# Layer 0 up to its routing as one block with one fixed order of stages

**Profile.** One profiled execution on the slowest core, in us unless ns is written; L12 is line 12 of the kernel. 1 busy time (PEld: TensorE's weight loads), 2 busy tenths in 40 slices (PEclk: granted clock), 3 DMA queues, 4 the chain that ended last, 5 costly groups with the idle time before them and its releaser, 6 DMA issues. The chain is left out here.

```text
span 1827.4 us, 27013 instructions
## 1 busy us (share of the span) xinstructions
PE 1337.8 (73%) x8169; PEld 802.9 (44%) x8248; DVE 1118.6 (61%) x3113; ACT 953.5 (52%) x1385; POOL 348.8 (19%) x379
## 2 busy tenths in 40 slices
PE   4577744329768785799999999998999779666651
PEld 3355534228768753233333333333333357455541
DVE  2656565015545577688888878887888848522112
ACT  2333311103222374788888778887888637433320
POOL 0000011752335183100000000000000000535433
PEclk9888875659879887999999999999999979867775
DMA  6600000112222246222222221222120040112222
GB/s 195 202 0 0 0 12 8 63 53 70 59 58 70 57 144 169 34 38 35 38 38 36 33 40 31 37 35 43 28 37 17 4 139 9 52 42 62 69 55 62
DMA packets 115843, 99.47 MB, mean 54 GB/s; under 512 B 10818, under 2 KB 93216, under 8 KB 115680
## 3 DMA queue, kind: packets, MB, share of 16 engines
q1 hardware_dynamic: 98906, 76.22, 17.7%
q0 software_dynamic: 8192, 16.79, 3.2%
q10 hardware_dynamic: 8630, 5.06, 1.1%
HBM read 55.69 MB, written 42.34 MB: 54 GB/s over the span
## 5 line engine op out<-in xcount | busy, mean ns | idle before, releaser
L2157 ACT ACTIVATE probs<-scores_ps 128x1024 f32<-128x1024 f32 x512 | 508.4, 1026 | 116.6 <-PE scores_ps L2177 115.6
L2177 PE MATMUL scores_ps<-q_pack,k_pack 128*128 128x512 bf16 x946 | 279.1, 384 | 50.6 <-ACT probs L2157 20.4
L2194 PE MATMUL pv_ps<-probs,v_pad 128*32 128x512 f32 x2048 | 273.0, 605 | 1.1 <-ACT probs L2157 1.1
L2347 DVE TENSOR_SCALAR_CACHE_REDUCE junk<-sparse_scores,at 128x1024 f32<-128x1024 f32 x192 | 245.6, 1279 | 6.9
L2177 PEld LDWEIGHTS scores_ps<-q_pack,k_pack 128*128 128x128 bf16 x1024 | 72.8, 97 | 330.0 <-ACT probs L2157 170.1
L1152 PE MATMUL up_ps_experts<-x_t_experts,up_weights_now_experts 128*128 128x128 f32 x752 | 112.8, 298 | 96.1 <-DVE up_weights_now_experts L1059 54.6
L1130 ACT ACTIVATE hidden_experts<-pre_experts 128x512 f32<-128x512 f32 x94 | 59.3, 631 | 208.9 <-remote 107.1
L1152 PEld LDWEIGHTS up_ps_experts<-x_t_experts,up_weights_now_experts 128*128 128x128 f32 x752 | 100.1, 208 | 101.7 <-DVE up_weights_now_experts L1059 57.7
L1064 DVE TENSOR_TENSOR pre_experts<-up_ps_experts,weights_t 128x512 f32<-128x512 f32 x94 | 64.6, 687 | 105.3 <-PE up_ps_experts L1152 51.6
L2084 POOL COPY v_pad<-v 128x256 f32 (+1 forms) x16 | 6.2, 399 | 612.6 <-PE pv_ps L2194 612.5
L1159 PE MATMUL down_ps_experts<-weights_t,hidden_experts 128*128 x736 | 103.4, 287 | 0.0
(11 more groups left out here) (382 smaller groups left out, 2462.4 us busy)
## 6 DMA issues: line engine op xcount, KB each, us to landing
q_pack<-q_pieces_dram SPq DMA_DIRECT2D x135, 64.0 KB
k_pack<-k_pieces_dram SPq DMA_DIRECT2D x135, 64.0 KB
expert_rows_dram<-zeros SPq DMA_DIRECT2D x1, 6400.0 KB, 21.3
x_rows_experts<-expert_rows_dram SPq DMA_DIRECT2D x25, 256.0 KB
expert_rows_dram<-y_rows_experts SPq DMA_DIRECT2D x46, 128.0 KB
q_pieces_dram<-q_pieces_prep SPq DMA_DIRECT2D x12, 256.0 KB, 2.7
k_pieces_dram<-k_pieces_prep SPq DMA_DIRECT2D x12, 256.0 KB, 3.9
expert_rows_dram<-zeros SPq DMA_DIRECT2D x1, 2560.0 KB, 28.2
```

The lines of the kernel that those rows point to most:

```text
L2157: act.activation(probs[:, kt % 2, j, :], scores_ps[n % 2][:], ACT.Exp, scale=SCALE1).then_inc(exp_done, 1)
L2177: ins = pe.matmul(scores_ps[n % 2][:, c * 512 : c * 512 + 512], k_pack[group % 2][:, j, kt * P : kt * P + P], q_pack[group % 2][:, j, c * ...
L2194: ins = pe.matmul(pv_ps[32 * j : 32 * j + 32, c, :], v_pad[:, group % 2, kt, j, :], probs[:, kt % 2, j, c * 512 : c * 512 + 512], start=(k ...
L2347: step(dve.tensor_scalar(junk[:], s[:, t, :], at[:, t : t + 1], None, ALU.is_ge, ALU.add, accum_out=count[:, t : t + 1]))
```

**Timings so far.**

| | us |
|---|---|
| median of 3 runs | 1828.12 |
| lowest, highest | 1823.62, 1833.35 |
| profiled execution, its time | 1830.25 |
| its span in the trace | 1827.4 |
| TensorE busy (matmul) | 1337.8, 73% |
| VectorE busy | 1118.6, 61% |
| ScalarE busy | 953.5, 52% |
| GpSimd busy | 348.8, 19% |

**Computes.**

```python
mod = (_silu(L0_c) @ L0_wmod).reshape(4, 6, 1, -1)       # sa, ca, ga, sb, cb, gb for each batch
ga = (2 * (ga >= 0) - 1) * jnp.maximum(jnp.abs(ga), 0.25)   # gb alike
h = _layernorm(x) * (1 + ca) + sa
q, k, v = split(h @ qkv_w.T, 3)
att = softmax(causal(q @ k.T / sqrt(128)))
x = x + ga * ((att @ v) @ out_w.T + out_b)
h = _layernorm(x) * (1 + cb) + sb
probs = softmax(h @ router_w.T)
weights, idx = top_k(probs, 2); weights /= weights.sum() + 1e-9
x = x + gb * sum_k(weights[k] * expert[idx[k]](h))
```

**Modification.**

`setup`, `causal_attention` and `route` of layer 0 become one block, `front`. Each engine walks one text, `FRONT_ORDER`, and does the stages of it that are its own, all four batches unrolled. The key projection is folded into the query side (g = h (Wq' Wk) scale, scores = g h'), the output projection and its gate into the values. Normalisation is done by ScalarE as scale and bias, gates by GpSimd, and all PSUM is one ring of one [128, 1024] slot, for the rows of tiles 4 to 7, and six [128, 512] slots for all else. Weight transposes and the modulation of layer 1 are stages too. Positions are made for each batch, and batches 0 and 1 are scattered inside the block (`sd.0`, `sd.1`).

```diff
-def setup(nc, g, dram):
-def causal_attention(nc, g, rows):
-def route(nc, g, moe, dram, layer):
+FRONT_ORDER = """
+consts ct ctk cex sil fm col fmk row.0 colk wo row.1 rowk.0 wok row.2 rowk.1 st.0 fn rowk.2 ...
+ht.1.1 ce.3 g.1.0 gat.3 gk.0.1 v.0.1 gk.1.0 ex.0.0 sc.0.4 vk.0.1 no.2 nb.3 sc.0.1 mx.0.4 sc.0.2 ...
...
+ce2.1 po.0 vk.2.1 no2.1 vk.3.1 g.3.1 ix.0 sc.2.0 sc.2.1 sc.2.2 gk.3.1 v.3.0 mx.2.0 sd.0 mx.2.2 ...
+pt.2.6.0 ... ex.3.0 sc.2.7 ex.3.1 sd.1 ...
...
+lg.3 wk.15 wt.19 be.3 wt.17 ... po.3 exps h2.3 gates wt.18 wk.18 ix.3 te.3
+"""
+BIG_SCORES, SMALL_SCORES = 1, 6
+WIDE_FROM = 4
+SENT_EARLY = 2
+def front(nc, g, moe, up_nat, down_nat, expert_rows, dram):
...
+        big_ps = [a.ps(f"big_ps{i}", [P, T]) for i in range(BIG_SCORES)]
+        small_ps = [a.ps(f"small_ps{i}", [P, 512]) for i in range(SMALL_SCORES)]
...
+                def fold_queries():
+                    done(pe.matmul(take("fm")[:, 0:P], nat0[:, 0, :], nat0[:, 1, :], start=True, stop=True), "fm")
+                def fold_values():
+                    done(pe.matmul(take("fn")[:, 0:P], nat0[:, 2, :], out_t[:], start=True, stop=True), "fn")
+                def queries(b, h):
+                    done(pe.matmul(take("g", b, h)[:], fold_qk[:], h_t[:, b % 2, half(h)], start=True, stop=True), "g", b, h)
+                def score(b, i):
+                    to, n = take("sc", b, i), (i + 1) * P
+                    for c0 in range(0, n, 512):
+                        ins = pe.matmul(to[:, c0:c1], g_t[:, b % 2, i * P : i * P + P], h_t[:, b % 2, c0:c1], start=True, stop=True)
+                def attend_row(b, i):
+                    for n in range(i + 1):
+                        ins = pe.matmul(to[:, 0:C], probs_t[:, probs_t_ring.at(b, i), n, :], vv[:, b % 2, n, :], start=(n == 0), stop=(n == i))
...
+                def gate_fold(b):
+                    dve.tensor_tensor(fold_gated[:, b], fold_vo[:], ga, ALU.mult).then_inc(folded, 1)
+                def residual(b, i):
+                    step(dve.reciprocal(row_inv[:, one], row_total[:, one]))
+                    keep(dve.scalar_tensor_tensor(out=x, in0=slot_of("pv", b, i)[:, 0:C], scalar=row_inv[:, one], in1=x, op0=ALU.mult, op1=ALU.add), "pv", b, i)
+                    step(dve.bn_stats(stats_b[:, b % 2, i, :], x))
...
+                def normal(b):
+                    for n in range(b * NT, b * NT + NT):
+                        ins = act.activation(moe.h[:, n, :], g.x[:, n, :], ACT.Identity, scale=ln_a.rstd[:, n : n + 1], bias=ln_a.center[:, n : n + 1])
...
+                def send(b):
+                    pool.wait_ge(h2_ready, nth("h2", b))
+                    pool.wait_ge(send_ready, nth("ix", b))
+                    pool.wait_ge(cleared[0], 16)
+                    moe.send_rows(g, pool, b)
...
 def experts0(nc, g, moe, picked):
...
-                moe.send_rows(g, pool, rows_here)
+                for b in range(B):
+                    if b >= SENT_EARLY:
+                        moe.send_rows(g, pool, b)
+                    pool.wait_ge(g.rows_sent[b], 16 * 2 * NT)
+                    pool.sem_inc(rows_here, moe.tiles)
...
-                setup(nc, g, dram)
-                causal_attention(nc, g, rows)
-                moe = Moe(g, a, rows[0], 0)
-                route(nc, g, moe, dram, 0)
+                moe = Moe(a, rows[0])
+                front(nc, g, moe, v, sparse_v, rows, dram)
```

More of the change, by code:

```diff
@@ L602, with __init__ @@
 class Moe:
[L605 to L606 removed]
+    def __init__(self, a, rows):
+        self.tiles, self.slots = rows.tiles, rows.tiles * P
         self.rows = rows.rows
[L609 to L617 removed]
@@ L619, in send_rows @@
[L619 to L632 removed]
+        self.h = a.sb("expert_input", [P, TILES, C])
@@ L634, in loads, with send_rows @@
+        self.tile_expert = a.sb("tile_expert", [P, B * self.tiles + UNROLL], I32)
+        self.b2 = a.sb("down_bias0", [P, E, C])
+    def send_rows(self, g, pool, b):
+        for k in range(2):
+            for n in range(NT):
+                pool.indirect_dma_start(
+                    self.rows, bass.IndirectOffsetOnAxis(ap=g.pick0[:, b, k, n : n + 1], axis=0), self.h[:, b * NT + n, :], None
+                ).then_inc(g.rows_sent[b], 16)
     def loads(self, dram):
-        if self.layer == 0:
-            return [
-                (self.b2[:].rearrange("p e c -> p (e c)"), dram["L0_ffn_expert_b2"].rearrange("e c -> (e c)").partition_broadcast(P)),
-            ]
@@ new lines, with front_rings, turn_probs, keep_turned @@
+TURN_GROUPS = W_SLOTS // 4
+GROUPS_L1 = (W_SLOTS - W_SLOTS_L0) // 4
+GROUPS_UP = E * FC // 4
+WMOD_AT, NAT0_AT = W_SLOTS_L0 - 16, W_SLOTS_L0 - 4
+KEPT_BY_DVE = (0, 4, 8, 12, 16)
+BIG_SCORES, SMALL_SCORES = 1, 6
+WIDE_FROM = 4
+SENT_EARLY = 2
+MOD0_PARTS = (GA, SB, CB, GB)
+def front_rings():
+    big, small, probs, probs_t = Ring(BIG_SCORES), Ring(SMALL_SCORES), Ring(3), Ring(2)
+    def score(b, i):
+        (small if i < WIDE_FROM else big).take("sc", b, i)
+    def turn_probs(b, i, h):
+        small.take("pt", b, i, h)
+    def keep_turned(b, i, h):
+        if h == 0:
+            probs_t.take(b, i)
+    stages = dict(sc=score, pt=turn_probs, pk=keep_turned, ex=lambda b, i: probs.take(b, i))
+    for name in ("ct", "col", "row", "fm", "wo", "fn", "tu", "g", "v", "pv", "tu2", "lg", "po", "wt", "m1"):
+        stages[name] = lambda *at, name=name: small.take(name, *at)
+    walk(FRONT_ORDER, stages)
+    return big, small, probs, probs_t
@@ new lines, in front @@
+def front(nc, g, moe, up_nat, down_nat, expert_rows, dram):
+    nth = Nth(FRONT_ORDER)
+    big, small, probs_ring, probs_t_ring = front_rings()
+    SCALE = float(C) ** -0.5
+    with ExitStack() as ctx:
+        a = Alloc(nc, ctx, "_front")
+        nat0 = g.wt0[:, NAT0_AT : NAT0_AT + 4, :]
+        wmod = g.wt0[:, WMOD_AT:NAT0_AT, :].rearrange("p (l s) c -> p l (s c)", l=2)
+        nat1 = g.mods[1][:].rearrange("p b c -> p (b c)")[:, 0 : (W_SLOTS - W_SLOTS_L0) * P].rearrange("p (n c) -> p n c", c=P)
+        cond = a.sb("cond", [2 * B, C])
+        cond_t = a.sb("cond_t", [P, 2 * B])
+        cond_e = a.sb("cond_e", [P, 2 * B])
+        silu = a.sb("silu", [P, 2 * B])
+        silu_b = a.sb("silu_b", [P, B, P])
+        mod0 = a.sb("mod0", [P, B, 4, C])
+        sign = a.sb("gate_sign", [P, 2, C])
+        cols = a.sb("columns", [P, 4, B])
+        fold_qk = a.sb("fold_qk", [P, P])
+        out_t = a.sb("out_t", [P, P])
+        fold_vo = a.sb("fold_vo", [P, P])
+        fold_gated = a.sb("fold_gated", [P, B, P])
+        out_bias = a.sb("gated_out_bias", [P, B, C])
+        lam_e = a.sb("lam_exp", [P, 1])
+        sig = a.sb("sigmoid_lam", [P, 1])
+        cosig = a.sb("one_minus_sigmoid", [P, 1])
+        ln_a = Norm1(a, "ln0a", g.minus_half)
+        ln_b = Norm1(a, "ln0b", g.minus_half)
+        stats_b = a.sb("stats_b", [P, 2, NT, 6])
+        h_t = a.sb("h_t", [P, 2, T])
+        g_t = a.sb("g_t", [P, 2, T])
+        vv = a.sb("values", [P, 2, NT, C])
+        h2_t = a.sb("h2_t", [P, T])
+        probs = a.sb("probs", [P, 3, T])
+        probs_t = a.sb("probs_t", [P, 2, NT, P])
+        minus_max = a.sb("minus_max", [P, TILES])
+        row_total = a.sb("row_total", [P, TILES])
+        row_inv = a.sb("row_inv", [P, TILES])
+        shifted = a.sb("shifted", [P, TILES * (E + 1)])
+        exps = a.sb("exps", [P, TILES * (E + 1)])
+        code = a.sb("code", [P, NT, E])
+        chosen = a.sb("chosen", [P, 2, NT, E])
+        rank = a.sb("rank", [P, 2, NT])
+        masked = a.sb("masked", [P, NT, E])
+        top = a.sb("top", [P, NT])
+        sel = a.sb("selected", [P, NT, E], BF16)
+        more = a.sb("more", [P, E, NT])
@@ L692, in route @@
-        pos_ps = a.ps("pos_ps", [P, 512])
-        count_ps = a.ps("count_ps", [P, 512])
-        vec = a.sem("vec")
-        const_ready = a.sem("const_ready")
+        tiles = a.sb("tiles", [P, E])
+        ahead = a.sb("ahead", [P, E, E])
+        start = a.sb("start", [P, E])
+        start_row = a.sb("start_row", [P, E])
+        slot = a.sb("slot", [P, NT, E])
+        of_best = a.sb("of_best", [P, 2, NT, E])
+        row = a.sb("row", [P, 2, NT])
+        tile_no = a.sb("tile_no", [P, moe.tiles])
@@ new lines, in front @@
+        begun = a.sb("begun", [P, moe.tiles, E])
+        expert = a.sb("expert", [P, moe.tiles])
+        total = a.sb("total", [P, TILES])
+        share = a.sb("share", [P, TILES])
+        big_ps = [a.ps(f"big_ps{i}", [P, T]) for i in range(BIG_SCORES)]
+        small_ps = [a.ps(f"small_ps{i}", [P, 512]) for i in range(SMALL_SCORES)]
+        vec = a.sem("vec")
+        pool_vec = a.sem("pool_vec")
+        zeroed = a.sem("zeroed")
+        ident_ready = a.sem("ident_ready")
+        consts_ready = a.sem("consts_ready")
@@ new lines, in front @@
+        cond_loaded = a.sem("cond_loaded")
+        first_loaded = a.sem("first_loaded")
+        x_loaded = [a.sem(f"x_loaded{b}") for b in range(B)]
+        wmod1_loaded = a.sem("wmod1_loaded")
```

(314 more changed lines are left out.)

1050 lines of the change are left out of this document (373 added, 677 removed).

**Outcome.** The kernel now needs 7.0% less time.

The changed kernel takes 1699.14 us (median of 8 runs, 1696.2 to 1703.34) against 1827.0 us (8 runs): a ratio of 0.9297, 95% interval 0.9278 to 0.9317, so 127.9 us faster. The profiled execution took 1698.74 us, its span is 1696.2 us.

The account below looks back on a forecast made before the run. TensorE, about 159.5 us of work at 80% busy, was taken to bound the front block. Front end 303 to 224 saves 79, plus 45 behind it, less 8: 116 us, 1828 to 1712 us, range 1662 to 1765.

Parts of the forecast that it names:

- three thin blocks in series: Front until 303 us: three serial blocks keep no engine full; batches, routing and weight transposes should fill each other's waits.
- Block end at 224 us: Front block: ends near 209 us, plus 15 us for slowing by scatters, so 224 instead of 303, 79 us less.
- the work itself at 209 us: Front block before the scatter charge: 159.5 us of TensorE work, 80% busy from about 9 us, ends near 209 us.
- the scatters inside at 15 us for two batches: Front block: scatters of two batches slow its straight-line code too, adding 15 us.
- the scatters starve the engines of code: Expert stage, 311.87 to 401.99 us: engines wait for code absent while GpSimd scatters, 22.5 us a batch.
- 45 us less behind the block, less 8 for tiles lost: Expert stage: two batches' scatters moved forward take 45 us off; some 8 us of tiles finished meanwhile are lost.
- TensorE binds the block, so the folded work counts: Front block: TensorE keeps about 159.5 us, more than counted for any other engine; folding removes 8.2 and 13.3 us.
- The way to a slower kernel, a poor fixed order: Front block starves for code or stalls in its order, ends near 410 us; time 1898 us; slower given 0.03.

**Why the prediction was right in its time and wrong in several of its terms.**

I forecast 1712 us, a gain of 116; it was 1699.1, a gain of 127.9. The main cause is the mixed order: with the same instructions batch after batch, much as in the kernel before, and no early scatters, the kernel took 1808.3 us; with them mixed, 1709.3; with the early scatters too, 1699.1. Of the 127.9 us the order is 88 to 99 (the 11 are layer 1's gates, which the kernel of 1808.3 us makes last), the early scatters 10 (14 by the ratios), and folding, the lighter VectorE, the early start and all else in the diff together 18 to 29.

- *That three thin blocks in series were the loss, and that mixing four batches, routing and transposes would win most of it*: right. TensorE, at work in 181 of 303 us before, is at work in 156 of 222; without early scatters it is busy 118 of 139 us in the middle of the block.
- *Block end at 224 us*: 222.6, but by two errors that cancel. I put the work itself at 209 us, from 159.5 us of TensorE's work at 80% busy; without scatters the block ended at 195.4. The 80% was near (78% from 9 us on), the work was too large: TensorE was busy 145.3 us, at a mean granted clock of 0.91 where the three blocks had 0.83. And I put the scatters inside at 15 us for two batches; they cost 27.2. I had given a batch a third of the 22.5 us that it takes in the expert stage, and had no row for that.
- *That the scatters starve the engines of code, so that ScalarE waits for instructions*: this is the step that failed. A gather, indirect DMAs on GpSimd too, runs in the changed kernel from 317 to 337 us and meets an expert loop that has gone round for nearly 90 us; TensorE falls from 43.05 busy in 47 us to 8.79 in 20, ScalarE waits 8.9 us for what the profile calls remote (a semaphore whose instruction had not ended just before), and the record of the DMA queues has no instruction packet in that window. Nor has it one between 117 and 137 us, where ScalarE stands for 10.17 us in the block. By the Trainium skill, "Runtime: NRT & Kernel Launch", section "Instruction fetch mechanics", code comes in blocks of 16 KiB over a DMA queue; this trace agrees, with 60 packets and 0.98 MB on its queue 8 (the other instruction queue, 14, has 51 of some 8 KB), which is why their absence counts. With the early scatters replaced by plain stores to consecutive rows from SyncE the kernel took 1674.6 us, and from GpSimd 1679.6 us: the straight-line code of the other engines and the bytes are the same, and the waits for remote are gone. It is GpSimd's indirect form, or the scattered rows that go with it. The waits themselves are for TensorE: all 19 that ScalarE and VectorE have for remote from 53 to 340 us end with a semaphore event of TensorE, 1.8 to 16.0 us after the end that the record gives its matmul.
- *45 us less behind the block, less 8 for tiles lost*: 37 us net were forecast, 42.5 measured from the first scatter to the first gather, so most of the deduction was too much. The step from the block to the first scatter also shrank, from 8.9 to 4.9 us.
- *TensorE binds the block, so the folded work counts*: half right. Putting work for 23.9 us of TensorE back cost 8.4 us. At the end of the block TensorE is through at 213 us: GpSimd's gates of layer 1 run from 196 to 218 us and hold its last scaling to 222.6.
- *The way to a slower kernel, a poor fixed order*: it exists. With the batches in sequence and the scatters ahead of the next batch's gates in GpSimd's queue, the same stages took 1851.7 us, 1.4% slower than before.

Left open: how indirect DMAs hold TensorE's results back, and what the one wide and six narrow PSUM slots are worth, which no run varied.

**What to carry to other kernels.**

Stages bound by short waits gain most from being one block in which each engine walks a mixed order: here 88 to 99 of 128 us, with no instruction removed. Price a scatter by what the other engines fail to do while it is issued, in the place where it goes; moving it from a starved stage into a busy one gave back 27 of 44 us. A plain store from another queue, where the rows allow it, costs less, by 24.5 us here. In an engine's in-order queue, nothing that others wait for may stand behind it.

**What the runs showed of the hardware.**

Sixteen indirect DMAs of 128 rows from GpSimd take 20 us to issue and cost the block 13.6 us, while the DMA engines are 13% busy. In the experts' loop, beside sixteen indirect gathers, TensorE did 8.79 us of work in a stretch of 20, where its pace just before (43.05 in 47) gives 18.3. ScalarE and VectorE stand for up to 12 us at a time in the block (16.5 in the expert stage) in waits for TensorE's semaphores, whose events come 1.8 to 16.0 us after the recorded ends of the matmuls. Those ends are modelled, so it stays open whether the matmul or its signal is late. Sixteen plain DMAs of the same tiles are issued in 8.8 us and bring no such wait; from SyncE they cost the block nothing (195.2 us against 195.4). By the Trainium skill, "SBUF — State Buffer", section "SBUF: two separate sides", VectorE shares a port with GpSimd while TensorE and ScalarE have their own and wait for nobody. The trace with plain stores from GpSimd agrees for VectorE: two of its instructions of 0.23 us took 4.31 and 2.37 us and ended with GpSimd's scalings. ScalarE's 10.17 us are a wait for TensorE, so that port does not explain them by itself; no run here settles what does. TensorE, busy 28.71 us of the 48 with scatters, was granted a mean clock of 0.80 there, a mixture of its two levels; without them, busy 43.41 us of the same stretch, it had 1.00, the full 2.4 GHz.
